# Two attention stages: a batch's last two units of values moved into the next step, and the copies around them reordered

### Which function is being tuned?

```python
q, k, v = heads(x @ Wqkv)                    # 16 heads of 8, 256 tokens
scores = einsum("bhqd,bhkd->bhqk", q, k)     # first attention: rotated, decayed, causal
attn = softmax(scores, axis=-1)              # second: q, k, v are normalised per head
out = einsum("bhqk,bhkd->bhqd", attn, v)
x = x + out @ Wo.T
```

### What was edited?

The last two units' value matmuls (`unit_v` of units 14 and 15) move on TensorE from the end of a step to the next one, behind the first two units' scores. On ScalarE the copy of the third operand goes ahead of the last exponential, the copy of the second half of the weighted values (`weighted_out(..., 1)`) behind the first exponential of the next step, and `divided_out` one exponential later. The transposes back and the divisions come one or so units later on TensorE and VectorE. No instruction is added or taken away, and both attentions get the same edits.

```diff
--- before.py
+++ after.py
@@ -1233,19 +1233,19 @@
                 if has(s + 3):
                     dve.wait_ge(comb.s_gate, s + 4)
                 add(0, 0)
+                maxima(3, 4)
                 if has(s - 2):
                     divide(s - 2, 0)
-                maxima(3, 4)
                 add(0, 1)
                 maxima(4, 5)
                 add(1, 0)
                 if has(s + 1):
                     split_b(s + 1, v)
                 maxima(5, 6)
+                add(1, 1)
+                maxima(6, 7)
                 if has(s - 2):
                     divide(s - 2, 1)
-                add(1, 1)
-                maxima(6, 7)
                 do(stats, 0)
                 maxima(7, 8)
                 for n in range(5):
@@ -1313,19 +1313,19 @@
                 maxima(1, 2)
                 add(0, 1)
                 maxima(2, 3)
-                if has(s - 2):
-                    divide(s - 2, 0)
                 add(1, 0)
                 maxima(3, 4)
                 if has(s + 1):
                     split_a(s + 1, v)
+                if has(s - 2):
+                    divide(s - 2, 0)
                 maxima(4, 5)
                 add(1, 1)
                 maxima(5, 6)
+                do(stats, 0)
+                maxima(6, 7)
                 if has(s - 2):
                     divide(s - 2, 1)
-                do(stats, 0)
-                maxima(6, 7)
                 if has(s + 1):
                     split_b(s + 1, v)
                 do(stats, 1)
@@ -1590,8 +1590,6 @@
                 v = 1 - u
                 if has(s - 1):
                     queries_out(s - 1, v)
-                if has(s - 2):
-                    weighted_out(s - 2, u, 1)
 
                 def exps(lo, hi):
                     for c in range(lo, hi):
@@ -1599,6 +1597,8 @@
                             unit_exp(s - 1, c)
 
                 exps(0, 1)
+                if has(s - 2):
+                    weighted_out(s - 2, u, 1)
                 if has(s):
                     values_out(s, u)
                 exps(1, 2)
@@ -1616,9 +1616,9 @@
                 exps(5, 8)
                 if has(s + 2):
                     project_out(s + 2, u, 1)
+                exps(8, 9)
                 if has(s - 2):
                     divided_out(s - 2)
-                exps(8, 9)
                 if has(s + 1):
                     copies_of_b(s + 1, v)
                 exps(9, 10)
@@ -1635,16 +1635,15 @@
                 exps(13, 14)
                 if has(s + 1):
                     operands_out(s + 1, v, 1)
-                exps(14, 16)
+                exps(14, 15)
                 if has(s + 1):
                     operands_out(s + 1, v, 2)
+                exps(15, 16)
 
             def full_step(s, u):
                 v = 1 - u
                 if has(s - 1):
                     queries_out(s - 1, v)
-                if has(s - 2):
-                    weighted_out(s - 2, u, 1)
 
                 def exps(lo, hi):
                     for c in range(lo, hi):
@@ -1909,19 +1911,19 @@
 
             def side_work(s, u, n):
                 v = 1 - u
-                if n == 0 and has(s - 2):
+                if n == 1 and has(s - 2):
                     back(s - 2, u, 0)
                 if n == 0 and has(s + 2):
                     tiles(s + 2, u)
                 if n == 2 and has(s - 3):
                     routed_tiles(s - 3, v)
-                if n == 3 and has(s - 2):
+                if n == 4 and has(s - 2):
                     back(s - 2, u, 1)
                 if n == 3 and has(s + 2):
                     project(s + 2, 0)
                 if n == 5 and has(s - 3):
                     route.pe_L(pe, s - 3, v, psL)
-                if n == 6 and has(s - 2):
+                if n == 7 and has(s - 2):
                     divided(s - 2)
                 if n == 6 and has(s + 2):
                     project(s + 2, 1)
@@ -1950,6 +1952,9 @@
                     for hh in range(2):
                         for c in range(2):
                             scores(u, c, hh)
+                if has(s - 2):
+                    unit_v(s - 2, u, UNITS - 2)
+                    unit_v(s - 2, u, UNITS - 1)
                 if has(s - 1):
                     e_open(s - 1, 0)
                     e_mask(0, 0)
@@ -1977,9 +1982,6 @@
                     side_work(s, u, n)
                 if has(s + 1):
                     operands(s + 1, v, 3)
-                if has(s - 1):
-                    unit_v(s - 1, v, UNITS - 2)
-                    unit_v(s - 1, v, UNITS - 1)
 
             def full_step(s, u):
                 v = 1 - u
```

### What does the profiler show before the change?

How to read it: one execution, slowest core, us unless ns; L and a number is a source line. 1 busy time by engine, 2 the same in 40 slices (tenths; PEclk the granted TensorE clock), 3 DMA queues, 4 the chain that set the end, 5 groups by cost and what they waited for, 6 DMA issues and landing times. The chain is left out here.

```text
span 1783.6 us, 35926 instructions
## 1 busy us (share of the span) xinstructions
PE 1277.1 (72%) x11158; PEld 875.9 (49%) x11158; DVE 1099.2 (62%) x4020; ACT 756.5 (42%) x1558; POOL 881.9 (49%) x1164
## 2 busy tenths in 40 slices
PE   3349946988888885996335886388888888848870
PEld 2239943555554543996224775133443444337760
DVE  6622235788888653222884443689988888544445
ACT  1112214766676651221111222268877877612220
POOL 5845534344555423454774655243565555335650
PEclk9999975999999985998556998569988988869995
DMA  9312224455000001222224765000000000037754
GB/s 286 121 42 72 72 63 119 117 119 124 24 27 11 15 14 30 61 73 76 83 61 135 205 194 166 18 13 13 25 23 20 16 13 14 15 91 206 201 165 145
DMA packets 105375, 146.64 MB, mean 82 GB/s; under 512 B 14192, under 2 KB 84336, under 8 KB 105264
## 3 DMA queue, kind: packets, MB, share of 16 engines
q1 hardware_dynamic: 85824, 107.33, 22.2%
q0 software_dynamic: 17408, 35.82, 5.9%
q10 hardware_dynamic: 2032, 2.10, 0.4%
HBM read 80.79 MB, written 64.40 MB: 81 GB/s over the span
## 5 line engine op out<-in xcount | busy, mean ns | idle before, releaser
L1159 DVE TENSOR_REDUCE a_mx<-a_psS 128x2 f32<-128x512 f32 (+1 forms) x512 | 314.3, 617 | 73.1 <-PE a_psS L1797 62.0
L1587 ACT ACTIVATE a_PT<-a_psE 128x512 f32<-128x512 f32 (+1 forms) x512 | 275.1, 551 | 98.8 <-PE a_psE L1840 95.1
L1797 PE MATMUL a_psS<-a_KT,a_QT 54*128 54x256 bf16 (+1 forms) x1024 | 183.4, 277 | 49.6 <-DVE a_mx L1159 40.6
L1840 PE MATMUL a_psE<-a_QM,a_KT 56*128 56x256 bf16 (+1 forms) x1024 | 185.2, 275 | 14.9 <-issue 9.4
L2244 PE MATMUL e_psH<-e_rowsT,e_w 128*128 128x256 f32 x640 | 165.0, 403 | 40.2 <-DVE e_rowsT L2284 20.1
L2323 POOL DMA_INDIRECT slots_y<-e_y,e_ids x160 | 155.3, 970 | 46.6 <-issue 26.0
L1864 PE MATMUL a_psV<-a_PT,a_vx 128*32 128x256 f32 (+1 forms) x2048 | 163.9, 393 | 0.0
L2275 ACT ACTIVATE e_sg<-e_psH,e_w 128x256 f32<-128x256 f32 x160 | 67.1, 470 | 228.2 <-PE e_psH L2244 168.7
L2244 PEld LDWEIGHTS e_psH<-e_rowsT,e_w 128*128 128x128 f32 x640 | 120.5, 198 | 63.3 <-DVE e_rowsT L2284 21.9
L2158 POOL DMA_INDIRECT slots_y<-e_y,e_ids x128 | 124.2, 970 | 48.9 <-POOL e_ids L2156 29.4
L2122 ACT ACTIVATE e_hT<-e_psH 128x1024 f32<-128x1024 f32 x64 | 65.5, 1023 | 182.8 <-PE e_psH L2094 182.8
(11 more groups left out here) (356 smaller groups left out, 3026.2 us busy)
## 6 DMA issues: line engine op xcount, KB each, us to landing
e_w<-in_pack SPq DMA_DIRECT2D x80, 450.0 KB
slots_x<-tail SPq DMA_DIRECT2D x8, 2193.0 KB, 12.6
e_rows<-slots_x SPq DMA_DIRECT2D x80, 129.0 KB
e_rows<-spans_x SPq DMA_DIRECT2D x64, 129.0 KB
a_got<-slots_y SPq DMA_DIRECT2D x32, 256.0 KB
t_got<-slots_y SPq DMA_DIRECT2D x32, 256.0 KB
slots_y<-e_y,e_ids POOLq DMA_INDIRECT x288
spans_x<-tail SPq DMA_DIRECT2D x4, 1032.0 KB, 9.8
```

The lines of the kernel that those rows point to most:

```text
L1159: nc.vector.tensor_reduce(mx[u][:, t, 4 * g + r:4 * g + r + 3:2], psS[c % 2][:, :, 0:cols], AX, ALU.max).then_inc(s_max, 1)
L1587: nc.scalar.activation(PT[:, c % 4, :, q0:SEQ], psE[c % 2][:, :, q0:SEQ], ACT.Exp).then_inc(s_e, 1)
L1797: ins = nc.tensor.matmul(psS[c % 2][:, hh, 0:cols], QT[u][64 * r:64 * r + MAXR, k, t * P:(t + 1) * P], KT[u][64 * r:64 * r + MAXR, k, 0:co ...
L1840: ins = nc.tensor.matmul(psE[c % 2][:, hh, q0:SEQ], KT[u][64 * r:64 * r + MAXR + 2, k, kt * P:(kt + 1) * P], QM[u][64 * r:64 * r + MAXR + ...
```

### How long did it take before?

| | before |
|---|---|
| time, median of 3 runs | 1783.55 us (1779.01 to 1784.63) |
| time of the profiled execution | 1785.37 us |
| span of the profile | 1783.6 us |
| mean granted TensorE clock | 0.857 |
| busy, TensorE matmuls | 1277.1 us (72%) |
| busy, VectorE | 1099.2 us (62%) |
| busy, ScalarE | 756.5 us (42%) |
| busy, GpSimd | 881.9 us (49%) |

### What was expected?

VectorE's row maxima were taken to pace the middle of each attention. Gains of 12.8 us at the steps' starts, less about 5.5 us given back, left 7 us gained: 1776.5 us predicted, range 1768 to 1786.

### What happened to the run time?

Slower: a run takes 1.2% more time than it did.

The changed kernel is slower. In ten runs of each it took 1801.95 us (1793.5 to 1805.97), the kernel before 1778.86 us (1767.78 to 1788.65); the ratio is 1.012, with a 95% interval of 1.009 to 1.0149. The profiled execution took 1808.79 us with a span of 1806.9 us, for 1783.6 us before. That is slower by 1.2%, against a forecast of some 0.4% faster.

What follows compares the result with a forecast made beforehand.

Steps and rivals of the forecast that it cites:

- The gain at a step's start: Start of each attention step: reordered copy and value matmuls gain near 0.45 us (full, a cap) and 0.35 us (causal).
- what is given back: ScalarE, next step's start: weighted-values copy delays the second exponential about 0.6 us, giving back near half, about 5.5 us.
- the sum: Both attentions: 16 x 0.45 + 16 x 0.35 = 12.8 us, less about 5.5 us, so 7 us gained.
- the way to end slower: Early units, if ScalarE paces: later second exponential and division add 0.2 us a step, 1790 us; slower had chance 0.12.

### Why was the prediction wrong?

**The main cause.** The causal attention lost 25.9 us in nine steps of its middle (244.3 for 218.4 us), because the second half of each batch's way back (transposes, division, transposes, copy) was put one unit later. Done alone in the kernel before, that part made it slower by 1.03% (0.74% to 1.33%); undone alone in the changed kernel, it turned 1.2% slower into 1.1% faster than before. It costs little by itself and much through TensorE's clock. Each 27.3 us step of the changed kernel has about 6.5 us at half clock (mean 0.88; before 0.95), and of the 25.9 us 21.7 us are longer busy time of TensorE for the same matmuls. With TensorE's idle time filled the clock stayed at 1.00 and the nine steps took 220.8 us, though the stretched VectorE work was still there.

**The gain at a step's start.** The forecast was that the copy of the third operand, put one exponential earlier, and the value matmuls, moved out from ahead of the query transposes, bring the first maximum forward by 0.35 us in the causal attention and at most 0.45 us in the full one. In the causal attention that was right in size: the first maximum came 0.98 to 1.06 us behind the closing copy for 1.29 to 1.33 us, some 0.3 us earlier. In the full attention the size was right by luck. The step on which the forecast rested had 0.93 us of idle time ahead of that maximum, but every other one had only some 0.78 us, and with the new order the middle steps have 0.76 to 0.82 us: the first maximum gained some 0.1 us. Yet the steps became 0.4 us shorter: at a granted clock of 1.00, steady steps took 23.7 to 24.7 us with the new order and 24.2 to 24.8 us with the old one (six steps, of the kernel before and two others that keep the old order there). Over eight steps VectorE's maxima waited 6.5 us for scores and before 10.2 us, 0.46 us a step less, so most of it came at later maxima. The rest of the 0.8 us a step that the profile shows there (201.8 to 195.4 us in eight steps) goes with the clock, 0.98 for 0.91. With the full attention's part alone the kernel took 0.9959 of the time before (0.9931 to 0.9988). The forecast also read that TensorE's query transposes began 0.20 us after they could; the row says that TensorE stood idle for 0.20 us ahead of them, and the copy that released them had ended 0.15 us before.

**The step that failed was the one on what is given back.** It said that the second exponential is delayed by the copy that now stands ahead of it, and that near half of a gain of 12.8 us goes back there. It priced one delay, on ScalarE. The later way back, which the change puts one unit on in three engines, had no term in the sum; it stood only in the way to end slower, at 0.2 us a step and with a chance of 0.12 for all of that. It measured 2.3% of the time, each kernel taken beside the one before on its own chip: with the way back put where it was in the causal attention, and the moved values and the late second exponential kept, the kernel was 1.08% faster than before (0.78% to 1.39%) instead of 1.2% slower. And the half that was to go back was mis-sized too. In that faster kernel the 0.3 us of the causal step's start were gone by unit 6's maximum, 7.96 and 8.11 us behind the closing copy in two steps that follow each other, for 7.95 and 7.93 us in the kernel before, and its steps at full clock (22.3 to 23.3 us) are no shorter than those of the kernel before at full clock (22.4 to 23.4 us); all of that was given back, while the full attention kept its 0.4 us. What the kernel gained in the causal attention, 218.4 to 204.3 us in nine steps, it gained because the five long steps of the kernel before (24.6 to 26.4 us, with stretches at half clock) are gone, which the sum had no term for either.

**How one unit became 2.9 us a step.** In the middle of a causal step VectorE sets the pace (TensorE waited 17.8 us for its maxima in the nine steps before), and it shares its time there with GpSimd's rotation. In the changed kernel VectorE stood idle 0.76 us for the later transposes (7.6 us in nine steps), the maxima's pieces behind that took 0.73 us for 0.23 us, and so it reached the two operand casts when the rotation had begun: they took 0.92 and 0.82 us for 0.28 and 0.38 us. The Trainium skill, "SBUF — State Buffer", in "SBUF: two separate sides", calls the port pair that VectorE and GpSimd share "an exclusive lock, not a bandwidth split". The trace agrees so far as the casts are short whenever they stand clear of the rotation and long whenever they meet it. With the late way back alone the wait was only 0.6 us in nine steps and the loss still came, so the loss doesn't need the wait; with the casts put ahead of the rotation, the time fell back to that of the kernel before (1.0002, 0.9979 to 1.0026), and other VectorE work was stretched in their place. At full clock, with TensorE filled, the wait and the stretched work together cost 4.4 us in nine steps (220.8 against 216.4 us in the equally filled kernel before). The remainder is the clock. The stretched work leaves TensorE waiting 1.81 us and, soon after, 1.11 us for the maxima, where the kernel with the early way back has one wait of 1.24 us, and behind these waits the granted clock falls from 2.4 to 1.2 GHz for some 6 us, in which TensorE is busy throughout and paces the step. "TensorE: Matmul & The Clock Gate", in the Trainium skill, has it in Part 1 that "the default state is throttled, and activity releases the throttle"; the filled kernels agree, since activity put into the waits kept the clock at 1.00 in nine steps of 24.5 us.

**What the range left out.** The kernel before already had half-clock stretches in some causal steps (24.6 to 26.4 us) and none in others (22.4 to 23.4 us). The trace had this before the prediction, with what goes along with it: of nine steps, the four of 25.0 to 26.4 us have a small copy of VectorE (128x32, bf16) at 2.04 us or more, beside GpSimd's rotation, and TensorE then waits 2.59 or 2.60 us for a maximum. Three of the short ones have that copy at 0.55 us and a wait of 1.23 us. The other two, a long one of 24.6 us and a short one of 23.0 us, have waits of 1.89 and 1.88 us. So a small shift of VectorE against GpSimd can move a step either way: the mean step went from 24.3 us down to 22.7 us in one kernel and up to 27.1 us in another. The forecast took the steps as they were and moved them by a few tenths of a microsecond.

**What stays open.** The order of sizes is clear in these steps: all nine with a single wait of 1.24 us kept the full clock, all nine with waits of 1.81 to 1.89 and 1.11 us lost it. But of two steps of the kernel before with waits of 1.88 and 1.89 us one kept it and one did not, and in the kernel with the full attention's part alone three causal steps had their half-clock stretch in their first 9 us, far from that wait. So what tips the clock isn't settled here. Nor is what stretches the maxima's pieces from 0.23 to 0.73 us in every step with the late way back. They stood as far ahead of the rotation as before; the late way back puts the next batch's projection ahead of the divided ones' transposes on TensorE, and so the rotation's input is ready earlier, which would fit, but no run tested it alone. That the half-clock stretch recurs at the same place in each step of the changed kernel, with lengths of 27.2 to 27.4 us, suggests that the step and the clock's changes fell into step with each other; this is argued, not shown.

### What carries over to other kernels?

When a change moves several things, price each move on the engine that has no slack in that stretch, also those that come along only for the dependency's sake; here the moves without one companion gain 1.1%, and that companion costs 2.3% on top of them (1.0% when it is done alone). Before forecasting, list the steps of a loop with their granted clock and with the times of the same small instructions: where some steps have half-clock stretches or a stretched copy and others none, a shift of under a microsecond can change which, and that is worth more than the shift. A few idle-time matmuls in otherwise equal kernels tell the clock's part from the chain's own, though they cost 1 us a step here and so are a probe and no gain.

### What did the runs show of the hardware?

The clock fell behind two short waits of TensorE, 1.81 and 1.11 us, with some 1 us of work between them; the longest wait in those steps was 1.89 us. A VectorE cast of 128x256 from f32 to bf16 in SBUF took 0.28 us clear of GpSimd's rotation and up to 0.93 us beside it, and when the casts were moved away other small VectorE operations met it in their place: a 128x16 operation of two tensors took 0.78 us on average there and 0.16 us in the changed kernel's step. A copy of 128x32 in bf16 took 0.55 us in some steps of the kernel before and 2.04 to 2.10 us in others, beside that same rotation.
